# Order of statistics, final scaling and shift in the last eight tiles of a Mamba-and-FFN layer

### What is the reference?

```python
# x: (4, 2048, 2048)
x = x + _layernorm(attn(_layernorm(x)))            # attn: norm, in_proj, conv, selective scan, out_proj
x = x + _layernorm(ffn(_layernorm(x)))             # the change acts on the last two operations of this line
def ffn(x):                                        # top-2 of 8 logits gives comb_w
    shared = (silu(x @ sh_gate.T) * (x @ sh_up.T)) @ sh_down.T      # inner size 8192
    routed = (silu(x @ r_gate.T) * (x @ r_up.T)) @ r_down.T         # inner size 1024
    return shared + routed * comb_w[:, None]
def _layernorm(x, eps=1e-5):
    m = mean(x, -1); v = var(x, -1)
    return (x - m) / sqrt(v + eps)
```

### What does the change do?

For the tiles 1 to 6 VectorE takes `stat5` of the tile before ahead of `fin` of the one before that, and `bias5` ahead of the second addition; for tile 7 `fin` moves ahead of `bias5`. ScalarE takes `shift` ahead of the second square in every tile, as it did in tile 7 only. No operation is added or removed.

```diff
--- before.py
+++ after.py
@@ -1086,11 +1086,8 @@
         for tt in range(1, NTT):
             sq5(tt, 0)
             r5(tt - 1)
-            if tt == NTT - 1:
-                shift(tt - 1, 0, 2048)
+            shift(tt - 1, 0, 2048)
             sq5(tt, 1)
-            if tt < NTT - 1:
-                shift(tt - 1, 0, 2048)
         r5(7)
         shift(7, 0, 1024)
         shift(7, 1024, 2048)
@@ -1490,17 +1487,11 @@
         d_out(z, 1, 0)
         for tt in range(1, NTT):
             d_out(z, 0, tt)
-            if tt < NTT - 1:
-                if tt >= 2:
-                    fin(tt - 2, 0, 2048, tt - 1)
-                stat5(tt - 1)
-                d_out(z, 1, tt)
-                bias5(tt - 1)
-            else:
-                stat5(tt - 1)
-                bias5(tt - 1)
+            stat5(tt - 1)
+            if tt >= 2:
                 fin(tt - 2, 0, 2048, tt - 1)
-                d_out(z, 1, tt)
+            bias5(tt - 1)
+            d_out(z, 1, tt)
         fin(6, 0, 1024, 7)
         stat5(7)
         bias5(7)
```

### What did one profiled run look like?

The page is one execution under the profiler, slowest core; times in us unless marked ns, Lnnn a source line. Parts: engine busy times, 40 slices in busy tenths (PEclk is TensorE's granted clock), DMA queues, the critical chain, the costliest instruction groups (busy, mean ns, idle before and its releaser), DMA issues.

```text
span 1743.9 us, 19711 instructions; the slowest of 8 cores (1733.5 to 1743.9 us)
## 1 busy us (share of the span) xinstructions
PE 1646.6 (94%) x7648; PEld 748.9 (43%) x7648; DVE 507.1 (29%) x684; ACT 286.0 (16%) x458; POOL 98.4 (6%) x156
## 2 busy tenths in 40 slices
PE   5585999899999999999999999999999999999995
PEld 3233434344444444444444444444444444444442
DVE  4677687201311131022102212103101310230036
ACT  1467733400010000000000000000000000000035
POOL 2030130000000000000000000000000000000000
PEclk9687999999999999999999999999999999999998
DMA  9935685653253335324442696343533254346234
GB/s 159 193 88 153 136 146 123 145 95 73 49 98 73 73 61 109 73 48 97 75 82 56 102 169 121 73 78 67 97 73 73 49 100 81 62 91 127 73 121 169
DMA packets 24186, 171.32 MB, mean 98 GB/s; under 512 B 4448, under 2 KB 4576, under 8 KB 7328
## 3 DMA queue, kind: packets, MB, share of 16 engines
q0 software_dynamic: 17632, 135.01, 42.9%
q1 hardware_dynamic: 6464, 35.05, 5.5%
HBM read 288.28 MB, written 16.78 MB: 175 GB/s over the span
## 4 chain that ended last, share of the span: by engine, by line
PE 89%; issue 3%; DVE 3%; ACT 2%; DMA 1%; POOL 1%; DVEq 0%; ACTq 0%; SPq 0%; POOLq 0%
PE big L554 56%; PE big L575 27%; PE big L500 1%; DMA s_xtB<-xtok 1%; PE big L412 1%; DVE s_xs L1174 1%; PE big L404 1%; PE big L423 1%; DMA s_o<-ones 1%; PE big L478 1%; PE big L489 0%; POOL s_pr L1544 0%; DVE s_dBu L1165 0%; ACT s_z4T L859 0%; ACT s_junk L835 0%
## 5 line engine op out<-in xcount | busy, mean ns | idle before, releaser
L554 PE MATMUL big<-s_z4T,s_gubuf 128*128 128x512 bf16 x4608 | 1008.0, 381 | 5.7 <-ACT s_z4T L859 5.7
L554 PEld LDWEIGHTS big<-s_z4T,s_gubuf 128*128 128x128 bf16 x4608 | 451.3, 98 | 555.8 <-issue 20.6
L575 PE MATMUL big<-s_wdbuf,s_h 128*128 128x512 bf16 x2304 | 501.9, 380 | 0.0
L575 PEld LDWEIGHTS big<-s_wdbuf,s_h 128*128 128x128 bf16 x2304 | 225.9, 98 | 274.7 <-issue 4.3
L1256 DVE TENSOR_TENSOR s_h<-big,s_gs 128x512 bf16<-128x512 f32 x136 | 94.1, 692 | 824.1 <-PE big L554 823.6
L1058 ACT ACTIVATE s_gs<-big 128x512 bf16<-128x512 f32 x133 | 79.4, 597 | 1243.3 <-PE big L554 1243.2
L1281 DVE TENSOR_TENSOR s_facc<-big,s_facc 128x1024 f32<-128x1024 f32 x96 | 117.6, 1225 | 218.2 <-PE big L575 218.2
L1517 POOL DMA_DIRECT2D s_gubuf<-Wgu x80 | 42.6, 533 | 929.5 <-PE big L554 919.4
L1174 DVE TENSOR_TENSOR_SCAN s_xs<-s_dA,s_state,s_dBu 128x512 f32<-128x512 f32 x36 | 47.6, 1322 | 8.1 <-DVE s_dBu L1165 7.2
L818 ACT ACTIVATE s_dA<-big,s_A 128x512 f32<-128x512 f32 x48 | 32.9, 685 | 45.2 <-PE big L478 29.8
L1520 POOL DMA_DIRECT2D s_wdbuf<-Wdn x20 | 10.8, 538 | 462.8 <-PE big L575 439.8
(11 more groups left out here) (179 smaller groups left out, 521.0 us busy)
## 6 DMA issues: line engine op xcount, KB each, us to landing
s_gubuf<-Wgu POOLq DMA_DIRECT2D x80, 1024.0 KB, 7.9
s_wdbuf<-Wdn POOLq DMA_DIRECT2D x20, 2048.0 KB, 14.3
s_xcb<-xTc POOLq DMA_DIRECT2D x16, 512.0 KB, 20.0
s_x2e<-x_stash SPq DMA_DIRECT2D x8, 1024.0 KB, 5.5
out<-s_x2e SPq DMA_DIRECT2D x7, 1024.0 KB, 4.0
x_stash<-s_mrA SPq DMA_DIRECT2D x6, 1024.0 KB, 11.9
s_xtA<-xtok SPq DMA_DIRECT2D x4, 1024.0 KB, 11.8
s_xtB<-xtok SPq DMA_DIRECT2D x4, 1024.0 KB, 8.8
```

What stands on the lines that cost most here:

```text
L554: m = e.matmul(slot[q_of(n)][:, 512 * up:512 * up + 512], gubuf[L % NGR][:, 2048 * up + 128 * kk:2048 * up + 128 * kk + 128], z4T[g][:, 51 ...
L575: m = e.matmul(slot[q_of(n)][:, 512 * b:512 * b + 512], h_sb[g][:, 512 * k + 128 * (tt % 4):512 * k + 128 * (tt % 4) + 128], wdbuf[G % 2][ ...
```

### What were the times without the change?

| | before |
|---|---|
| device time, median of 3 runs | 1743.72 us (1742.28 to 1744.31) |
| the profiled execution's own time | 1745.43 us |
| its span, slowest core (1) | 1743.9 us |
| spans of the 8 cores | 1733.5 to 1743.9 us |
| TensorE busy | 1646.6 us (94%) |
| VectorE busy | 507.1 us (29%) |
| ScalarE busy | 286.0 us (16%) |

### Faster or slower?

Change in run time: -0.22%.

Against the kernel before, the changed kernel takes 0.9978 of the time, 95% interval 0.9971 to 0.9985: 0.22% less, about 3.8 us of 1744 (2.6 to 5.1 us by the interval). The median over its 23 runs is 1741.64 us; that of the 23 runs of the kernel before is 1745.14 us. (Some of the executions of either kernel were disturbed by a lower clock on one die; the ratio leaves them out.)

The account below looks back on a forecast made before the run. It took VectorE's and ScalarE's lag behind TensorE's last down-projection to set the end: bias5(7) at 1732.4 instead of 1735.67 us, so 1743.7 - 3.3 = 1740.4 us, 8 times in 10 between 1738.9 and 1742.1.

Parts of the forecast that it names:

- the near-even chances (0.42 and 0.54): Whole kernel: 0.42 for faster by over 0.2%, 0.54 for within 0.2%; slower had 0.04.
- The sum: Last tile: first addition at 1722.7 us, bias5(6) 1727.0, fin(6)'s half 1729.5, stat5(7) 1730.7, bias5(7) 1732.4 instead of 1735.67.
- the slower way: Tile loop: the 2.67 us bias5 wait recurs every tile, 8.3 us instead of 7.68, about 1747.6 us; slower had 0.04.
- VectorE could hold TensorE's pace: Last down-projection: VectorE's own work is 5.7 us a tile against TensorE's 6.9, with about 1 us to spare.
- the tail behind bias5(7): End of the kernel: the halves and last stores after bias5(7) stay untouched, the same on all cores.
- one mechanism: Middle tiles: statistics go ahead of fin, which fills ScalarE's logarithm and exponential time; shift gets the rest of a tile's time.

### Why was the prediction right?

The main cause of the measured outcome: before, the loop through VectorE and ScalarE took 7.68 us a tile and TensorE 6.91, so the two engines fell behind and still had that work to do when TensorE had finished. After, the tiles follow each other at 6.91 us, and on all 8 cores bias5 of the last tile starts 6.33 to 6.34 us after TensorE's last matmul instead of 9.63 to 9.65: 3.30 us earlier, of the 3.8 us (2.6 to 5.1) that the ratio of 0.9978 stands for. The rest of that lies within the ratio's interval, and no trace shows a cause for it. The lag at the end is less than 7.68 - 6.91 = 0.77 us added up over the tiles, because VectorE first used up its own idling for TensorE: before, it idled 2.21 us ahead of the first addition of tile 1 and not at all from tile 5 on. The last tile's first addition started 1.51 us before TensorE's end before the change and 3.28 us before it after.

Point by point:

- The forecast was 1740.4 us, 3.3 us or 0.19% less; measured was 0.22% less (0.15 to 0.29). The saving was counted from 1743.7 us, the median of three runs of the kernel before; over 23 runs that is 1745.14 us, so the saving is what is compared here, not the absolute time. Whether it passes 0.2% the interval leaves open, as the near-even chances (0.42 and 0.54) had it.
- The sum followed the last tile through its first addition, bias5(6), the first half of fin(6), stat5(7) and bias5(7). Counted from TensorE's end, the trace of the kernel after has each of the five within 0.05 us of it: bias5(7) was forecast 6.38 us behind that end and measured at 6.33. So the mechanism was right in its steps, and not only in its total. Its terms are rounded: as printed, 1722.7 + 1.2 + 0.9 + 2.3 give 1727.1, where it has 1727.0, and the 8.3 us of the slower way are 5.66 + 2.67 = 8.33.
- It said that VectorE could hold TensorE's pace with about 1 us a tile to spare. Measured: on every core VectorE idled 0.92 to 1.66 us for TensorE ahead of the first addition of each of the tiles 2 to 7.
- It said that the tail behind bias5(7) would stay. From bias5(7) to the last store it was 4.51 us before and after. From there to the end of the span it took 3.72 us before and 4.27 us after on the slowest cores, but 3.7 to 5.3 and 3.7 to 6.1 us over all cores: this differs from core to core more than the change could move it.
- The way to a slower time, that the 2.67 us of idling before bias5 would recur in every tile, didn't come: in the kernel after, bias5 of a middle tile starts 1.55 us after the start of the exponential that it needs, right behind fin, with no idling. It idled for ScalarE in the first tile (2.44 us, where ScalarE loads a table for 1.28 us and there is no fin yet to fill the time) and in the last.
- It spoke of the statistics under fin and the shift's earlier place as one mechanism. The runs showed them to be two ways to the same end: ScalarE's reorder alone gave 2.68 us, VectorE's alone 2.86, both together 3.30. Each alone brings the loop under or to TensorE's pace (6.77 and 6.93 us); below that pace VectorE only waits longer for TensorE in a middle tile. With the last tile's order alone the gain was 0.30 us and the period stayed at 7.68; with no reorder but half the columns left out of the final scaling of five tiles it was 3.40 us.
- Of the 4.5 us by which the last addition came earlier (5.62 to 1.12 us after TensorE's end), 1.2 us was given back, most of it in the 1.11 us for which the first half of fin(6) then idled for shift(6). The sum had this wait in it.

That one engine's order reaches the other comes from each running its instructions in turn: VectorE's statistics stood behind fin, fin waited for the shift, and the shift stood behind a square on ScalarE. The Trainium skill (PSUM — Partial Sum Buffer, section "Engine vs sequencer instructions") says of the ScalarE and VectorE queues that they are "strict FIFO" (first in, first out). The timelines here agree: in all six kernels the steps of both engines start in the order of the program, and the 2.02 us of idling before the fin at 1712.39 in the kernel before held up the statistics behind it (1714.66), whose last input from ScalarE (1710.21, the sum of the second square) had been there for 2 us when fin started.

```profile
1710.21 0.19 ACT L1070 ACTIVATION_READ_ACCUMULATOR s_junk<-s_facc 128x1 f32 x1
...
1714.66 0.21 DVE L1452 TENSOR_SCALAR s_cols<-s_cols 128x1 f32<-128x1 f32 x1
```

### What carries over to other kernels?

When work trails a busy engine tile by tile, compare the period of the trailing loop with the period of that engine, not its busy share: VectorE was 29% busy over the kernel and 62% in this stretch (34.7 of 56 us), and its loop with ScalarE still set the end. Here the lag cost nothing while TensorE ran (55.42 us for the pass before and after) and was paid in one sum behind its last instruction, so it is read as the distance from there to the end, on the same core. Once the loop is under the leading engine's period, a further cut in a middle tile only lengthens the trailing engine's wait (0.92 to 1.66 us a tile here); either of two reorders, or a shorter step, may be enough.

### What did the runs show that was not expected?

The landing of the last store is the loosest part of the end: from its hand-over to the end of the span 3.7 to 6.1 us, on cores whose steps up to that hand-over, counted from TensorE's last matmul, agree within 0.02 us. Part of it is the rate at which the last 2 MB (tile 6 and both halves of tile 7) are stored: in the kernel after, core 2 moved mostly 350 to 430 GB/s up to the end and needed 4.27 us, while core 7 fell to between 172 and 198 GB/s for about 2.4 us and needed 6.07. Why its rate fell was not tested.

And the additions have one bump: the first addition of tile 4 starts 7.27 us after that of tile 3 in the kernel after, and that of tile 5 6.54 us later, where all the others are 6.90 to 6.92 apart; in the runs with either half of the change, and in the one with the shorter fin, it is 7.26 and 6.55. It comes where the tiles pass from the first group of four to the second. The profile puts the wait down to TensorE, but TensorE itself shows no pause there: it is busy for 7.00 us of every 7 us from 1667 to 1723. The cause is open; in the whole change the bump is gone a tile later, and doesn't reach the end.
